# Three DRAM sums instead of four at the end of a fused attention and expert kernel, read in eight pieces in the order of closing

### What does this kernel compute?

```python
x = x + xattn(layernorm(x), ctx)                      # 16 x 128 tokens x 256
# ffn(layernorm(x)):
topk_idx = top_k(softmax(xf @ w_cls.T) + bias, 8)
gu = einsum('ech,ehf->ecf', buf, w_gate_up)           # E=32 experts, 128 rows each
y  = einsum('eci,eih->ech', silu(g) * u, w_down)
out = einsum('tk,tkh->th', w_r, y_exp) * (1 + w_z.sum(-1))
x = x + out
```

### What was edited?

There are three sums. Expert e goes to sum e mod 3 up to the last, so sum 2 is closed by expert 29, sum 0 by expert 30 and sum 1 by expert 31. SyncE issues the reads in the order 2, 0, 1, each sum in eight pieces of 256 KB instead of four of 512 KB, and each sum's when it is closed. VectorE adds sum 0 to sum 2 piece by piece, then sum 1, and the output is stored in eight pieces. One array less is cleared during the attention.

```diff
-NACC = 4
+NACC = 3
-ACC_OF = [(e + 1) % 3 for e in range(21)] + [1, 2, 3, 1, 2, 3, 1, 2, 3, 2, 3]
+ACC_OF = [e % 3 for e in range(32)]
+READ_ORDER = (2, 0, 1)
...
-        CH = 4
+        CH = 8
...
-            for n in range(NACC):
-
-                sp.wait_ge(y_done, -(-(n + 1) * B * H // EW))
+            sp.wait_ge(y_done, -(-NACC * B * H // EW))
+            for n in READ_ORDER:
+
                 sp.wait_ge(added[n], 16 * ACC_OF.count(n))
                 for c in range(CH):
                     t = slice(c * B // CH, (c + 1) * B // CH)
...
                 sp.wait_ge(summed, c + 1)
-                sp.dma_start(out_v[:, t, :], sums[0][:, t, :]).then_inc(out_stored, 16)
+                sp.dma_start(out_v[:, t, :], sums[READ_ORDER[0]][:, t, :]).then_inc(out_stored, 16)
...
-            for n in range(1, NACC):
-                for c in range(CH):
-                    t = slice(c * B // CH, (c + 1) * B // CH)
-                    dve.wait_ge(ld_acc[0][c], 16)
-                    dve.wait_ge(ld_acc[n][c], 16)
-                    if n > 1:
-                        dve.wait_ge(part_sum, (n - 2) * CH + c + 1)
-                    dve.tensor_tensor(sums[0][:, t, :], sums[0][:, t, :], sums[n][:, t, :],
-                                      ALU.add).then_inc(summed if n == NACC - 1 else part_sum, 1)
+            first, second, third = READ_ORDER
+            for c in range(CH):
+                t = slice(c * B // CH, (c + 1) * B // CH)
+                dve.wait_ge(ld_acc[first][c], 16)
+                dve.wait_ge(ld_acc[second][c], 16)
+                dve.tensor_tensor(sums[first][:, t, :], sums[first][:, t, :], sums[second][:, t, :], ALU.add).then_inc(part_sum, 1)
+            for c in range(CH):
+                t = slice(c * B // CH, (c + 1) * B // CH)
+                dve.wait_ge(part_sum, c + 1)
+                dve.wait_ge(ld_acc[third][c], 16)
+                dve.tensor_tensor(sums[first][:, t, :], sums[first][:, t, :], sums[third][:, t, :], ALU.add).then_inc(summed, 1)
```

More of the change, by code:

```diff
@@ L171, in xattn_moe_program @@
         ld_w, ld_wl, ld_xe = sem("ld_w"), sem("ld_wl"), [sem(f"ld_xe{n}") for n in range(NXE)]
-        ld_acc = [[sem(f"ld_acc{n}_{c}") for c in range(4)] for n in range(NACC)]
+        ld_acc = [[sem(f"ld_acc{n}_{c}") for c in range(8)] for n in range(NACC)]
         table_clear, sums_clear, x2_stored, rows_out = sem("table_clear"), sem("sums_clear"), sem("x2_stored"), sem("rows_out")
```

### What did one profiled run look like?

One profiled execution on the slowest core, in us unless ns is written; L12 is line 12 of the kernel. 1 busy time (PEld: TensorE's weight loads), 2 busy tenths in 40 slices (PEclk: granted clock), 3 DMA queues, 4 the chain that ended last, 5 costly groups with the idle time before them and its releaser, 6 DMA issues.

```text
span 614.3 us, 13423 instructions
## 1 busy us (share of the span) xinstructions
PE 488.2 (79%) x4203; PEld 412.6 (67%) x4203; DVE 434.2 (71%) x1451; ACT 382.2 (62%) x1348; POOL 396.3 (65%) x577
## 2 busy tenths in 40 slices
PE   3889999999999998999899899999764105889600
PEld 2677898988888987888788788888542104666400
DVE  4668989989878887987898798779674301444336
ACT  3578898889877887787778788788741101333100
POOL 1246554556887788688778858877885671877530
PEclk9789999999998999999999999999988556999955
DMA  6800999100600150051010001001600002788989
GB/s 179 295 17 7 306 333 345 34 2 34 227 9 2 58 169 0 0 178 50 0 59 17 7 0 42 8 1 42 207 5 25 10 7 78 117 137 141 215 221 359
DMA packets 57584, 60.58 MB, mean 99 GB/s; under 512 B 7954, under 2 KB 52921, under 8 KB 57540
## 3 DMA queue, kind: packets, MB, share of 16 engines
q1 hardware_dynamic: 46788, 53.69, 27.7%
q0 software_dynamic: 10752, 6.35, 7.2%
HBM read 37.94 MB, written 38.88 MB: 125 GB/s over the span
## 4 chain that ended last, share of the span: by engine, by line
POOL 30%; issue 19%; PE 15%; DVE 13%; DMA 12%; ACT 7%; SPq 2%; POOLq 1%; DVEq 0%
POOL expert_rows L1018 14%; POOL prob L1057 8%; PE bank L371 8%; DMA token_sums<-q_parts 8%; POOL norm L1030 5%; ACT prob L635 4%; PE bank L477 3%; DVE prob L913 2%; PE bank L515 2%; DMA q_parts<-expert_rows 2%; POOL v_l L1037 2%; DVE nb L922 1%; DMA arena<-L_xattn_Wq 1%; DVE pT_l L884 1%; DVE oT_l L889 1%
## 5 line engine op out<-in xcount | busy, mean ns | idle before, releaser
L1057 POOL TENSOR_SCALAR prob<-prob,rps 128x128 f32<-128x128 f32 x256 | 101.2, 395 | 80.2 <-DVE rps L951 63.1
L1018 POOL DMA_INDIRECT expert_rows<-sendbuf,slot_idx x112 | 113.8, 1016 | 34.8 <-issue 28.9
L635 ACT ACTIVATE prob<-prob,nb 128x128 f32<-128x128 f32 x256 | 99.2, 390 | 18.1 <-DVE nb L922 17.8
L371 PE MATMUL bank<-xT_h,arena 128*128 128x256 f16 x512 | 100.2, 283 | 3.1 <-DVE xT_l L748 3.1
L1030 POOL TENSOR_TENSOR norm<-norm_arg,mhalf 128x5 f32<-128x5 f32 x65 | 77.2, 1187 | 29.9 <-DVE norm_arg L898 25.0
L477 PE MATMUL bank<-wo_h,oT_h 128*128 128x256 f16 x256 | 70.5, 275 | 9.7 <-DVE oT_l L889 9.5
L515 PEld LDWEIGHTS bank<-ones,q_sq 128*128 128x128 f32 x512 | 68.2, 195 | 11.5 <-ACT q_sq L619 3.0
L371 PE MATMUL bank<-xT_l,arena 128*128 128x256 f16 x256 | 72.6, 283 | 0.0
L913 DVE SCALAR_TENSOR_TENSOR prob<-bank,norm,mask_sb 128x128 f32<-128x128 f32 x256 | 71.6, 341 | 1.1 <-PE bank L371 1.0
L1074 POOL DMA_INDIRECT token_sums<-q_parts x32 | 49.5, 1547 | 35.1 <-DVE q_parts L975 17.3
L477 PE MATMUL bank<-wo_l,oT_h 128*128 128x256 f16 x256 | 70.4, 275 | 0.0
(11 more groups left out here) (146 smaller groups left out, 1296.2 us busy)
## 6 DMA issues: line engine op xcount, KB each, us to landing
arena<-token_sums SPq DMA_DIRECT2D x16, 512.0 KB, 6.7
token_sums<-zeros SPq DMA_DIRECT2D x3, 2048.0 KB, 8.1
expert_rows<-empty_row SPq DMA_DIRECT2D x1, 4624.0 KB, 20.3
q_parts<-expert_rows SPq DMA_DIRECT2D x32, 144.5 KB, 2.6
arena<-L_ffn_w_gate_up SPq DMA_DIRECT2D x2, 1792.0 KB, 15.8
arena<-L_ffn_w_gate_up SPq DMA_DIRECT2D x2, 1280.0 KB, 19.5
xg<-x SPq DMA_DIRECT2D x8, 256.0 KB, 3.8
cg<-ctx SPq DMA_DIRECT2D x8, 256.0 KB, 2.9
```

The source lines that it names most:

```text
L371: mm = pe.matmul(out_ap, lhsT=w, rhs=m, start=(n == 0), stop=(n == len(terms) - 1))
L635: ins = act_e.activation(p_h, p_h, ACT.Exp, bias=nb[r % 2][:, h:h + 1], accum_out=psm[r % 2][:, h:h + 1])
L1018: pool.indirect_dma_start(out=table, out_offset=bass.IndirectOffsetOnAxis(ap=idx[:, bb, k:k + 1], axis=0), in_=rows[:, bb, :], in_offset=N ...
L1057: ins = pool.tensor_scalar(prob[k][:, h, :], prob[k][:, h, :], rps[k][:, h:h + 1], P_SCALE, ALU.mult, ALU.mult)
```

### What were the times without the change?

| | before |
|---|---|
| time, median of 3 (lowest to highest) | 615.52 us (613.24 to 616.95) |
| time of the profiled execution / its span | 616.16 us / 614.3 us |
| busy PE / DVE / ACT / POOL | 79% / 71% / 62% / 65% |
| 32 accumulating adds, POOL, L1074 | 49.5 us, 1547 ns each |
| 16 reads of sums, 512 KB each (L359) | median 6.7 us from issue to landing |
| 4 output stores, 512 KB each (L363) | median 3.9 us from issue to landing |
| first issue of an output store | 606.10 us |

### Faster or slower?

Change in run time: -0.54%.

The changed kernel takes 611.24 us in the median of 20 runs (610.06 to 615.74), the kernel before 615.17 us in the median of 20 (611.40 to 620.34). The ratio is 0.9946 with a 95% interval of 0.9927 to 0.9964: faster by about 3.3 us. The ratio is taken over all these runs and is not the quotient of the two medians, which lie 3.9 us apart. The profiled execution took 610.78 us, its span is 608.7 us.

A forecast was written before the change was run, and what follows sets the result against it. DMA was taken as the bound from about 572 us: start 583.2, plus 21.9 us for 8.4 MB at 383 GB/s, 1.7 and 1.5 us, ends the span at 608.3 instead of 614.3. Forecast 609.5 us, range 606.0 to 612.8.

The forecast's parts named there:

- the early reads hold up the adds: End of the experts, from 571.91 us: an add sharing the DMA engines with reads lands after 9.73 us instead of 3.92.
- the pace of the adds is what the change buys: Last adds: they keep 1.9 us spacing, the 32nd starting at 583.1 instead of 593.51; most saved reads were hidden before.
- The forecast's own sum: From the 30th add's landing at 583.2 us: 21.9 us of transfers, plus 1.7 and 1.5 us, ends the span at 608.3.
- the end is DMA work in the open: Behind the 30th add: three reads and the store, 8.4 MB without a gap, take 21.9 us at 383 GB/s.
- the collision of the first reads with the last adds costs nothing: Last two adds: even if the 32nd needs 9.7 us, landing at about 593, reads keep the engines busy until then.
- over 0.5%: Whole kernel: chance 0.82 for faster by more than this, 0.14 for within it, 0.04 for slower by more.
- 1.5 for the last piece's sum and landing: End of the span: an estimated 1.5 us for the last piece's sum and its landing, added to the transfer time.
- The 1.7 us until the first bytes move: Start of the reads at 583.2 us: an estimated 1.7 us before bytes move, added to the transfer time.
- the smaller pieces would shorten the tail and might cost rate: Final reads and sums: half-size pieces shorten the tail by one half of a VectorE sum and may cost some rate.
- the missing clear brings nothing: During the attention: the clear that goes lies under the attention, so dropping it gains nothing.
- The strongest way to end slower: Last two adds wait behind 4 MB; reads of sum 1 start only at about 600, all in the open: about 617 us.

### Why was the prediction right, and the step that failed?

Stretches below run from the start of the first add to the end of the execution, or to the event that is named, each from one trace; ratios are to the kernel before, over 10 to 20 runs of each changed kernel.

**The measured time and its cause.** The time fell by 0.54%, about 3.3 us, because 2.1 MB less is read at the end. With the reads held back until the 30th add had landed and pieces of 512 KB, the stretch was 87.7 us with three sums and 92.9 us with four (ratios 0.9949 and 1.0009, about 3.7 us apart). With the kernel before left as it was, but its sum 0 not read, the ratio was 0.9956 (0.9930 to 0.9982): 2.7 of the 3.3 us without any other part of the change, and the rest is within the intervals.

**That the early reads hold up the adds: right.** Before, an add landed 3.9 us behind its start, and 6.0 to 9.7 us once reads ran beside it, and the last add started 71.3 us behind the first. After, it starts at 61.0 us (60.9 had been forecast), and with four sums but the reads held back it starts at 63.4 us. The Trainium skill says in "DMA: Bandwidth & Descriptors", section "Issuing engines are not separate DMA queues", that DMAs which ScalarE, SyncE or GpSimd issue run on the same 16 DMA engines and interleave. The traces agree: with all reads behind the last add no add took more than 4.9 us to land, against the 9.7 beside SyncE's reads.

**That the pace of the adds is what the change buys, since most of the saved 2 MB were hidden before: this step failed.** The pace by itself gives nothing that can be seen. With the four sums kept and only the reads held back, the adds were freed by 7.9 us and the time did not move: ratio 1.0009 (0.9980 to 1.0039), a gain of 0.2% at most. The early reads of the kernel before took time of the DMA engines that the adds needed, and the adds were the chain that the end hung on. So what the read less saves, it saves wherever the read stood: 2.7 us by the ratio with the reads early, 3.7 us with them held back. How much of its 5.5 us (2.1 MB at 383 GB/s) was hidden before is less sure: the 2.7 us have an interval of 1.1 to 4.3, and the trace has 3.8 (92.1 against 88.3 us).

The forecast's own sum says the same. It starts at the first read, behind the 30th add, and divides the bytes by 383 GB/s. For four sums with the reads held back it gives 5.5 us more than 608.3, which is 613.8, beside 614.3 before: the freed pace alone would have bought 0.5 us. The forecast kept its range because the sum counts the bytes and does not rest on what the pace is said to buy.

**That the end is DMA work in the open: right.** With VectorE's sums cut to a quarter of the columns the end did not come earlier (89.6 us behind the first add, against 88.2), and VectorE waited for a read ahead of each of the sixteen sums.

**That the collision of the first reads with the last adds costs nothing: right in direction, but a term is missing.** The last add took 7.5 instead of 3.7 us, and the second-last was not touched. When every read waited for all adds, the kernel lost 3.2 us, its whole gain (ratio 0.9998), so reading into the last add is right. But the stretch from first read to end was 1.3 us shorter there (25.8 against 27.1 us). That is about the price of the collision, which the forecast had put at nothing.

**The size: 6.0 us forecast, 3.3 us measured by the ratio.** The forecast was 609.5 us, measured are 611.24 us. The 0.54% (0.36 to 0.73%) only just meet the "over 0.5%" to which the forecast gave 0.82. The last add and the first read started where they were forecast, within 0.1 us. From the first read to the end the forecast had 25.1 us and the trace has 27.1. Of these 2.0 us about 1.3 are the collision. The tail adds to it: the last read lands at 602.9, its sum is done and the last store is issued at 603.80, that store lands at 608.3 and the span ends at 608.7. In the 5.7 us from 603.0 on the engines moved only 252 GB/s; at 383 the same 1.4 MB would have taken 3.75 us. By this estimate the engines' running dry at the end costs 1.95 us, where the forecast had 1.5 for the last piece's sum and landing. The 1.7 us until the first bytes move stood in the forecast without a source. In the kernel that held all reads back for the last add, 4 GB/s moved in the first microsecond behind the first read and 223 GB/s in the next, so it is nearer to 1 us.

For the last store alone, the Trainium skill gives a fit in "DMA: Bandwidth & Descriptors", section "Anatomy of one DMA — SWDGE (gpsimd) path", of 2.0 us and the bytes at 436 GB/s; an estimate by it is 2.6 us. It is made for DMAs that GpSimd issues, and the trace has 4.5 us for this store, which SyncE issues, and 3.6 to 3.7 for the seven ahead of it, which decides.

The other part of the miss is the starting point: the 614.3 us span that was subtracted from came from an execution of 616.16 us, 1.0 us above the median of 20.

**That the smaller pieces would shorten the tail and might cost rate: the rate is seen, in the time there is nothing.** Pieces of 512 KB gave 0.9949 (0.9927 to 0.9970) against 0.9946 for 256 KB.

**That the missing clear brings nothing: not contradicted.** The start of the first add, behind which all clears lie, was at 519.8 to 522.2 us in three traces with four sums and 519.2 to 520.6 in four with three, in ranges that overlap; a fraction of a microsecond is not excluded.

**The strongest way to end slower** was that the last two adds would wait behind 4 MB of reads. It did not happen: the second-last add landed 3.7 us behind its start, which is only 1.7 us after the first read was issued, and the last 7.5 us behind its own.

### What carries over to other kernels?

A transfer put early "behind" a chain of other transfers is not free if the chain needs the same DMA engines. Here reads held back until the chain was nearly through changed nothing that could be seen (ratio 1.0009), and a read dropped gave back 2.7 to 3.7 us of the 5.5 us that its bytes take at 383 GB/s, early or late. So count the bytes between the last stretch with idle DMA engines and the end, and try to remove bytes before reordering them. In a forecast by bytes over rate, add the last piece's own way out (its sum, its issue and its landing) from measured landings, since the engines are not full during it.

### What did the runs show of the hardware that had not been expected?

In the changed kernel, with pieces of 256 KB (2 KB for each partition), reads and stores ran at 381 to 392 GB/s from 590 to 600 us. With pieces of 512 KB (4 KB for each partition) and all else the same they ran at 419 and 405 GB/s in the same windows, but at 367 GB/s once mostly stores were left. The cause is open. The Trainium skill's rule in "DMA: Bandwidth & Descriptors", section "Bandwidth", to batch transfers to 1 MiB or more, given for loads that GpSimd issues, points the same way, though here the gain in rate did not show in the time.

A row of engine instructions without a break is no proof that the engine is the limit. VectorE's sixteen sums took 10.8 us without idle time, and three quarters less work in each did not bring the end forward (ratio 0.9963, 0.9937 to 0.9989, against 0.9946), because the pieces arrived every 0.67 us, as fast as it added them.
